# Attention scores contracted over 96 and 97 rows in place of 128 zero-padded rows

## What was changed

`qs` and `kas` have 97 rows and `kbs` has 96. The zero rows are gone, and so are the memsets that wrote them: two on VectorE at the start, one on GpSimd at the start and two on GpSimd after the first projections. The row of ones moves from `kbs` to `kas`, in both of its sets. First scores contract over 96 rows, second scores over 97 and 96. The waits that counted the memsets are adapted.

```diff
-        qs = at("qs", [P, 2, HG, T], F32R, qs_at)
+        qs = at("qs", [KROWS + 1, 2, HG, T], F32R, qs_at)
...
-        kas = at("kas", [P, 2, HG, T], F32R, kas_at)
+        kas = at("kas", [KROWS + 1, 2, HG, T], F32R, kas_at)
...
-        kbs = at("kbs", [P, HG, T], F32R, kbs_at)
+        kbs = at("kbs", [KROWS, HG, T], F32R, kbs_at)
...
-                pool.memset(kbs[KROWS:P, :, :].bitcast(F32), 0.0).then_inc(s_init, 1)
-                pool.wait_ge(s_init, 8)
-                pool.memset(kbs[KROWS:KROWS + 1, :, :].bitcast(F32), 1.0).then_inc(s_init, 1)
+                pool.memset(kas[KROWS:KROWS + 1, :, :, :].bitcast(F32), 1.0).then_inc(s_init, 1)
...
-                dve.memset(kas[KROWS:P, 0, :, :].bitcast(F32), 0.0).then_inc(s_wl, 1)
-                dve.memset(qs[KROWS:P, 0, :, :].bitcast(F32), 0.0).then_inc(s_wl, 1)
...
-                for rows in (qs, kas):
-                    pool.memset(rows[KROWS:P, 1, :, :].bitcast(F32), 0.0).then_inc(s_init, 1)
...
-                        if (b, g) == (0, 1):
-                            pe.wait_ge(s_init, 11)
...
-                            ins = pe.matmul(ps[:, slot + bank, 0:n_k], qs[:, g % 2, h, i * P:(i + 1) * P],
-                                            kas[:, g % 2, h, k0:k0 + n_k], start=True, stop=True)
+                            ins = pe.matmul(ps[:, slot + bank, 0:n_k], qs[0:KROWS, g % 2, h, i * P:(i + 1) * P],
+                                            kas[0:KROWS, g % 2, h, k0:k0 + n_k], start=True, stop=True)
...
                     pe.matmul(o, kas[:, g % 2, h, j * P:(j + 1) * P], qs[:, g % 2, h, w0:q1], start=True, stop=False)
-                    pe.matmul(o, kbs[:, h, j * P:(j + 1) * P], qs[:, g % 2, h, w0:q1],
+                    pe.matmul(o, kbs[:, h, j * P:(j + 1) * P], qs[0:KROWS, g % 2, h, w0:q1],
...
-                pe.wait_ge(s_wl, 4)
+                pe.wait_ge(s_wl, 2)
```

More of the change, by code:

```diff
@@ L1309, in _ @@
                     dve.tensor_copy(qb_b[:, c, :], bias_s[:, c:c + 1].to_broadcast([P, P])).then_inc(s_qbb, 1)
-                dve.wait_ge(s_init, 9)
+                dve.wait_ge(s_init, 8)
                 for c in range(2):
```

## The program it belongs to

```python
scores = jnp.einsum('bqhd,bkhd->bhqk', q, k)
scores = scores + jnp.einsum('bqr,bkr->bqk', q_rope, k_rope)[:, None]
scores = scores / scale
scores = jnp.where(causal[None, None], -jnp.inf, scores)
w = jax.nn.softmax(scores, axis=-1)
```

## Where the time went without the edit

| what | value |
|---|---|
| median of 3 executions | 1582.01 us (1575.55 to 1585.6) |
| profiled execution, its time | 1582.01 us |
| profiled execution, its span | 1579.8 us |
| TensorE (PE) busy | 1291.5 us, 82% of the span |
| VectorE (DVE) busy | 820.6 us, 52% |
| ScalarE (ACT) busy | 625.6 us, 40% |
| GpSimd (POOL) busy | 386.6 us, 24% |
| share of TensorE in the chain of work that ended last | 65% |

### One profiled run, no edit

One profiled execution on the slowest core, in us unless ns is written; L12 is line 12 of the kernel. 1 busy time (PEld: TensorE's weight loads), 2 busy tenths in 40 slices (PEclk: granted clock), 3 DMA queues, 4 the chain that ended last, 5 costly groups with the idle time before them and its releaser, 6 DMA issues.

```text
span 1579.8 us, 23345 instructions
## 1 busy us (share of the span) xinstructions
PE 1291.5 (82%) x7084; PEld 924.8 (59%) x7085; DVE 820.6 (52%) x2744; ACT 625.6 (40%) x1307; POOL 386.6 (24%) x532
## 2 busy tenths in 40 slices
PE   3769998997878989787899797964289999999980
PEld 2435665665555666555566564543268888888860
DVE  4456565585765567565458575353743333333326
ACT  2105554443444545343454343531433333333324
POOL 5401133013143111314301312112312222222225
PEclk9759999998998999898999898995589999999995
DMA  5842237522135453032752212106511111111119
GB/s 178 191 90 38 37 99 172 110 42 51 21 97 133 97 103 55 28 54 91 168 112 44 49 22 48 28 26 229 160 44 54 47 53 47 53 48 52 48 45 309
DMA packets 84371, 133.29 MB, mean 84 GB/s; under 512 B 15360, under 2 KB 47104, under 8 KB 84128
## 3 DMA queue, kind: packets, MB, share of 16 engines
q1 hardware_dynamic: 65104, 83.87, 25.0%
q0 software_dynamic: 13440, 42.95, 7.9%
q10 hardware_dynamic: 5744, 5.43, 1.1%
HBM read 90.99 MB, written 43.07 MB: 85 GB/s over the span
## 4 chain that ended last, share of the span: by engine, by line
PE 65%; DVE 15%; DMA 6%; POOL 5%; issue 4%; ACT 2%; SPq 1%; ACTq 0%; DVEq 0%; POOLq 0%
PE ps L936 13%; PE ps L753 8%; PE ps L923 8%; PE ps L768 7%; PE ps L724 7%; PE ps L754 6%; PE ps L698 6%; POOL xs L517 3%; DVE nm L1107 3%; DMA scr_q<-stg 2%; PE ps L834 2%; PE ps L944 2%; DVE own_block L1112 2%; DMA kas<-scr_k 2%; DMA qs<-nmaxT 2%
## 5 line engine op out<-in xcount | busy, mean ns | idle before, releaser
L1010 ACT ACTIVATE pT<-ps 128x512 f32<-128x512 f32 (+3 forms) x768 | 357.8, 490 | 440.2 <-PE ps L754 434.3
L753 PE MATMUL ps<-qs,kas 128*128 128x512 f32 (+2 forms) x768 | 305.0, 403 | 28.3 <-DVE stg L1137 10.2
L1107 DVE TENSOR_REDUCE nm<-ps 128x1 f32<-128x512 f32 (+3 forms) x256 | 227.1, 887 | 157.0 <-PE ps L724 156.5
L754 PE MATMUL ps<-qs,kbs 128*128 128x512 f32 (+2 forms) x768 | 268.8, 355 | 0.0
L753 PEld LDWEIGHTS ps<-qs,kas 128*128 128x128 f32 x768 | 149.0, 194 | 180.3 <-ACT pT L1010 68.8
L724 PE MATMUL ps<-kas,qs 128*128 128x512 f32 (+2 forms) x768 | 218.7, 374 | 24.2 <-issue 8.9
L768 PE MATMUL ps<-pT,vaug 128*17 128x512 f32 (+3 forms) x1536 | 165.1, 503 | 62.2 <-POOL pT L525 62.2
L525 POOL TENSOR_SCALAR_AFFINE_SELECT pT<-pT 128x512 f32<-128x512 f32 x128 | 81.8, 641 | 472.6 <-ACT pT L1010 472.3
L724 PEld LDWEIGHTS ps<-kas,qs 128*128 128x128 f32 x768 | 139.5, 200 | 70.9 <-DVE nm L1112 32.3
L1112 DVE CUSTOM_DVE_ANT_0 own_block<-ps,tri_q 128x128 f32<-128x128 f32 x512 | 133.6, 282 | 58.1 <-PE ps L724 58.0
L754 PEld LDWEIGHTS ps<-qs,kbs 128*128 128x128 f32 x768 | 150.2, 196 | 7.7
(11 more groups left out here) (197 smaller groups left out, 1807.8 us busy)
## 6 DMA issues: line engine op xcount, KB each, us to landing
xb<-xs SPq DMA_DIRECT2D x72, 129.0 KB, 2.1
scr_q<-stg POOLq DMA_DIRECT2D x16, 512.0 KB, 5.4
scr_k<-stg POOLq DMA_DIRECT2D x16, 512.0 KB, 3.3
qs<-scr_r SPq DMA_DIRECT2D x32, 256.0 KB, 5.4
kas<-scr_r SPq DMA_DIRECT2D x32, 256.0 KB, 6.9
qs<-scr_q SPq DMA_DIRECT2D x64, 128.0 KB, 5.6
kas<-scr_k SPq DMA_DIRECT2D x64, 128.0 KB, 6.6
kbs<-scr_k SPq DMA_DIRECT2D x64, 128.0 KB, 3.6
```

What stands on the lines that cost most here:

```text
L753: pe.matmul(o, kas[:, g % 2, h, j * P:(j + 1) * P], qs[:, g % 2, h, w0:q1], start=True, stop=False)
L754: pe.matmul(o, kbs[:, h, j * P:(j + 1) * P], qs[:, g % 2, h, w0:q1], start=False, stop=True).then_inc(s_s2, 1)
L1010: act.activation(pT[:, s % 2, h, 0:q1 - q0], ps[:, BANK[("s2", b, g * N_S2 + k)], q0 - w0:q1 - w0], ACT.Exp, scale=ATT_SCALE).then_inc(s_e ...
L1107: dve.tensor_reduce(nm[:, 0, k:k + 1], both[:, 0:i * P], AX.X, ALU.max)
```

## Timing with the edit

Change in run time: +1.2%.

With the change the kernel takes 1597.99 us (median of 4, 1595.08 to 1603.57), before 1579.26 us (median of 4, 1575.55 to 1585.6): 18.7 us more. The ratio is 1.0118, with a 95% interval of 1.0073 to 1.0166.

A forecast was written before the change was run, and what follows sets the result against it. TensorE was taken to set the pace, busy for 82% of the span. Memsets 0 us and fewer matmul rows 0 us, DMA traffic unchanged, gave 1581 us, no change, with a range of 1568 to 1635 us, open upwards for the clock.

The forecast's parts named there:

- The memsets are worth nothing: VectorE at the start waits for a DMA, GpSimd idles after its memsets: removing them gains 0 us.
- The number of matmuls and their columns stay: 0 us: Score matmuls on TensorE: count and columns unchanged, no gain read from fewer rows, 0 us.
- The rival: Woven attention, roughly 900 us: idle rows lower TensorE's mean clock by 0.1, end near 1640 us; slower by over 1%: 0.32.
- No change: Whole kernel: stays within 1% of before, forecast 1581 us, chance 0.60.
- a slower end: Whole kernel: slower by over 1%, chance 0.32, with a lower TensorE clock as the strongest way there.

## Afterwards

### Why the prediction was wrong: rows of zeros keep the clock up

**The main cause.** Matmuls that read 96 or 97 rows in place of 128 zero-padded ones leave TensorE at 2.4 GHz for less of the time: up to 1240 us the kernel after spent 290 us at 1.2 GHz, the kernel before 235 us, by the granted clock of one trace each in windows of 2 us. The mean granted clock of an execution was 0.895 to 0.898 after and 0.910 to 0.916 before. The time rose from 1579.26 to 1597.99 us. Reading 96 and 97 rows with every memset left in place made the kernel slower by a ratio of 1.0102 (1.0075 to 1.0129), an interval that holds the measured 1.0118. Reading 65 rows in two of the three kinds of score matmul, and 97 in the third, took 1664.82 us in the fastest execution and 1704.07 us in the median, with TensorE at 0.50 from 120 to 220 us though busy for 99% of that time. With zeros in place of nearly the same rows of one operand, and 128 rows read, that stretch had 1.00 and the kernel took 1560.49 us. Why the rows that are read move the clock stays open.

**The memsets are worth nothing: right.** The prediction held that the start waits for a DMA and GpSimd idles after its memsets. On the timeline of the kernel after, VectorE's subtraction that opens the projections starts at nearly the same time, 14.88 against 15.05 us, after a longer wait:

```profile
4.71 6.92 POOL L312 MEMSET kas<- 1x8192 f32 x1
...
14.88 2.23 DVE L319 TENSOR_TENSOR wl<-w_in,wh 128x1984 fp32r<-128x1984 f32 x1 [12.88 <-DMA wr<-wrT]
```

The idle time ahead of it grew from 4.41 to 12.88 us. GpSimd's one memset of a single row over 8192 elements takes 6.92 us, about what the two that it replaces took together. Timeline of the kernel before:

```profile
4.71 3.51 POOL L312 MEMSET kbs<- 32x4096 f32 x1
...
8.27 3.51 POOL L314 MEMSET kbs<- 1x4096 f32 x1
```

**"The number of matmuls and their columns stay: 0 us": the step that failed.** For the length of a matmul at a given clock it is right: 427 ns over 97 rows against 424 over 128 at 1.00, and 760 over 96 against 761 over 128 at 0.50, for 512 columns. The Trainium skill, page "TensorE: Matmul & The Clock Gate", section "Why this matters for your kernels", says that a single matmul over 32 rows takes the same time as one over 128; the traces agree for the rows that ran here. But the sum took for granted that the clock stays too, and put the effect of fewer rows on it at nothing. The busy time of the score matmuls grew by 25.1 us. In place of 0 us the sum should have had 18.7 us; 13.7 us of them (1594.74 less 1581.0) came with fewer rows read and nothing else changed, and what is left is inside the intervals.

**The rival named the cause, not the size.** The prediction gave a lower clock, granted because rows of the array idle, as the strongest way to a slower end: a mean lower by 0.1 and 1640 us. In the stretch that it meant, 120 to 1010 us, the mean fell from 0.95 to 0.93 only, and over 120 to 1120 us from 0.93 to 0.91. The windows of PE of the kernel after, whose counterparts of before have 0.57, 0.93 and 0.84:

```profile
102.00:120.00 18.00, 10.19 (x30) 0.50 0.98 176
120.00:1120.00 1000.00, 856.27 (x4961) 0.91 0.35 77
1120.00:1230.00 110.00, 74.96 (x347) 0.78 0.29 88
```

Nor does each microsecond at half clock lengthen the kernel by half a microsecond here: the profiled execution has 55 us more of them and is 12.8 us longer. TensorE was busy for 25.7 us longer, but stood idle for 12.6 us less (288.3 us before, 275.7 us after, the span less the busy time), so a part of the longer work fell into time in which it had waited before. No change was given 0.60 and a slower end 0.32 because no row of before set rows against columns; the trace of before left the effect open.

The Trainium skill, page "TensorE: Matmul & The Clock Gate", section "The HAM clock gate", says that the clock is gated by how busy the engine has been recently, with two levels, half and full. The traces show the two levels, 0.50 and 1.00. Busy time alone doesn't give them here: from 120 to 220 us the kernel that reads 65 and 97 rows was busy for 99% and had 0.50, the one that reads 128 for 96% and had 1.00.

### What to carry to other kernels

Where TensorE sets the pace and its granted clock isn't at 1.00 throughout, rows of a matmul that hold only zeros need not be waste: here 128 rows beat 97 by 0.75%, and 96 and 97 by 1.0 to 1.2%. Before you trim a contraction, or when you split one, compare the granted clock of dense stretches in both traces, and look for matmuls that you did not touch and that grew. Padding costs a memset once; check that it sits beside a wait, as it did here.

### What the runs showed of the hardware

- The granted clock goes with the rows that matmuls read: a dense stretch of 100 us, 120 to 220 us, had 0.50 with 65 and 97 rows and 1.00 with 128. With 96 and 97 it had 1.00 too, and the loss lay in more time at 0.50 elsewhere, 290 against 235 us.
- The length of a matmul over 512 columns at a given clock doesn't go with them: at 0.50, 762, 760 and 761 ns over 65, 96 and 128 rows.
- Zeros in one operand are enough: with `kas` zero from row 64 on and 128 rows read, the clock in that stretch was 1.00.
- It isn't only how many groups of 32 rows are touched: 97 rows in every score matmul took 1.0075 (1.0052 to 1.0099) times as long as 128.
- The effect isn't proportional: the kernel took 0.9994 times as long with 96 rows in the first scores alone, 1.0053 with 96 and 97 in the second scores alone, 1.0102 with both.
- A memset of 1 partition by 8192 elements took 6.92 us on GpSimd, those of 1 and of 32 partitions by 4096 took 3.51 us each: the time went with the elements of a partition.
